# Attention scores in near and far parts of one matmul tiling, with masks, norm steps and V's copy moved between engines

### What does this kernel compute?

```python
mod = (silu(c) @ wmod).reshape(4, 6, 1, 128)          # shifts, scales, gates; gates kept at least 0.25 in size
h = layernorm(x) * (1 + ca) + sa
q, k, v = h @ Wq.T, h @ Wk.T, h @ Wv.T                # 16, 4, 4 heads of 64
scores = 30.0 * tanh((q . k / 8) / 30.0)
mask = (j <= i) & (j > i - 128)                       # each query sees 128 keys
x = x + ga * ((softmax(where(mask, scores, -1e30)) @ v) @ Wo.T)
h = layernorm(x) * (1 + cb) + sb
# each token goes to its best of 8 experts (up to 512 tokens each), times its gate
out = x + gb * gate * (relu(h_e @ W1[e] + b1[e]) @ W2[e] + b2[e])
```

### Which lines change?

- The probabilities of a tile are kept in another order. For each half of 64 keys the 64 queries of the other half (far) and those of its own half (near) lie apart. For far queries it is known for the whole block which tile's key counts, so far scores are computed once, straight into `own`, from the right tile. Only the near half is computed twice and merged: the merge, the mask and the masked copy go from 1024 to 512 columns.
- All score, sum and value matmuls of the tiles have the form 64 rows by 32 columns. A score call goes from 16 to 24 matmuls, a later tile's sums and values from 36 to 64. `sums` is now part of `attend`, which does the near sums, the far values and the far sums; `correct`, a call of its own that the schedule puts at some distance, does the rest. The sums take two banks where they took one.
- The DMA that put VM together is gone, with VM. V's copy out of PSUM moves from ScalarE to VectorE, V's differences from GpSimd to VectorE.
- The mask is a product with a 0/1 table on GpSimd where it was an affine select there. The second norm's first step moves from VectorE to ScalarE, its last two from VectorE to GpSimd, except for the last four tiles, which VectorE does in two joined steps. The naming of rows and the rounding of slots move from GpSimd to VectorE. The marks (`mark`, one-hot of the expert) stay on GpSimd but for some late tiles.
- The bank table and the order of calls on all engines are new.

The diff, without the bank table and the lists of calls:

```diff
+        NEAR, NEAR_KEPT = slice(REP * HALF, 3 * REP * HALF), slice(0, 2 * REP * HALF)
+        def near(a):
+            return slice((1 - a) * REP * HALF, (2 - a) * REP * HALF)
+        def far(a):
+            return slice(a * REP * HALF, (a + 1) * REP * HALF)
...
-            def mix_v(t):
-                if first(t):
-                    return
-                sp.wait_ge(v_kept, t // 2 + 1)
-                if t >= VM_RING:
-                    sp.wait_ge(pv_done, t - VM_RING + 1)
-                for half, tile in enumerate((t, t - 1)):
-                    sp.dma_start(VM[HALVES[half], t % VM_RING, :], V[HALVES[half], tile % V_RING, :]).then_inc(mixed_in[t % VM_RING], 16)
...
                     pe.matmul(dst, XL[:, k % 2, tok], WvH[:, :], start=False, stop=False)
                     last = pe.matmul(dst, XH[:, k % 2, tok], WvL[:, :], start=False, stop=True)
                 last.then_inc(v_projected, 1)
-                freed[n] = v_kept, k + 1
+                freed[n] = vd_done, later_tiles(2 * k + 1) + 1
             def project_q(k, g):
...
                 def q(a, lo, hi):
                     return Q[HALVES[a], k % Q_RING, h * REP:(h + 1) * REP, j * P + lo:j * P + hi]
-                def keys(a, tile, lo, hi):
-                    at = tile % 2 * P
-                    return K[HALVES[a], tile // 2 % K_RING, h, at + lo:at + hi]
+                def keys(a, tile, lo):
+                    at = tile % 2 * P + lo
+                    return K[HALVES[a], tile // 2 % K_RING, h, at:at + B]
+                def heads(at):
+                    return at.rearrange("p (r n) -> p r n", n=HALF)
+                if not first(t):
+                    n, ps = take_two("before", t, h)
+                for lo in range(0, P, B):
+                    there = HALF - lo // HALF * HALF
+                    for a in range(2):
+                        pe.matmul(heads(own[lo:lo + B, a, far(a)]), keys(a, t if first(t) or lo < HALF else t - 1, lo),
+                                  q(a, there, there + HALF), start=True, stop=True, tile_position=(HALF * a, lo))
+                for lo in range(0, P, B):
+                    here, from_ = lo // HALF * HALF, 0 if first(t) else lo % HALF
+                    for a in range(2):
+                        last = pe.matmul(heads(own[lo:lo + B, a, near(a)])[:, :, from_:HALF], keys(a, t, lo),
+                                         q(a, here + from_, here + HALF), start=True, stop=True, tile_position=(HALF * a, lo))
                 if first(t):
-                    for half in range(2):
-                        for a in range(2):
-                            last = pe.matmul(own[HALVES[half], a, :].rearrange("p (r n) -> p r n", n=P),
-                                             keys(a, t, half * HALF, (half + 1) * HALF), q(a, 0, P), start=True, stop=True)
                     last.then_inc(scored, 1)
                     return
-                n, ps = take_two("before", t, h)
-                for lo in range(0, P, B):
+                for lo in (B, 3 * B, 0, 2 * B):
+                    here, to = lo // HALF * HALF, lo % HALF + B
                     for a in range(2):
-                        pe.matmul(own[lo:lo + B, a, :].rearrange("p (r n) -> p r n", n=P)[:, :, lo:P], keys(a, t, lo, lo + B),
-                                  q(a, lo, P), start=True, stop=True, tile_position=(HALF * a, lo))
-                for lo in range(P - B, -1, -B):
-                    for a in range(2):
-                        last = pe.matmul(ps[lo:lo + B, a, :].rearrange("p (r n) -> p r n", n=P)[:, :, 0:lo + B],
-                                         keys(a, t - 1, lo, lo + B), q(a, 0, lo + B), start=True, stop=True,
-                                         tile_position=(HALF * a, lo))
+                        last = pe.matmul(heads(ps[lo:lo + B, a, near(a)])[:, :, 0:to], keys(a, t - 1, lo),
+                                         q(a, here, here + to), start=True, stop=True, tile_position=(HALF * a, lo))
                 last.then_inc(scored, 1)
                 freed[n] = freed[n + 1] = merged, merges(t, h)
+            def near_p(p, t, g, half):
+                return p[HALVES[half], (2 * t + g // 2) % P_RING, (1 + g % 2) * REP * HALF:(2 + g % 2) * REP * HALF]
+            def near_m(t, g, half):
+                return PM[HALVES[half], (2 * t + g // 2) % P_RING, g % 2 * REP * HALF:(g % 2 + 1) * REP * HALF]
+            def far_p(t, g, half):
+                return PR[HALVES[half], (2 * t + g // 2) % P_RING, 3 * (g % 2) * REP * HALF:(3 * (g % 2) + 1) * REP * HALF]
             def attend(t):
-                n, ps = take_two("pv", t)
-                def out_of(c, x, g):
-                    return ps[32 * g:32 * g + 32, c, x * 2 * P:(x + 1) * 2 * P].rearrange("p (r n) -> p r n", n=HALF)
-                def probabilities(p, rows, g, c):
-                    return p[rows, (2 * t + g // 2) % P_RING, g % 2 * REP * P:(g % 2 + 1) * REP * P].rearrange(
-                        "p (r n) -> p r n", n=P)[:, :, HALVES[c]]
-                if t % 2 == 0:
-                    pe.wait_ge(v_kept, t // 2 + 1)
-                if first(t):
-                    pe.wait_ge(masked, 2 * t + 2)
-                else:
-                    pe.wait_ge(exped, 2 * t + 2)
-                    pe.wait_ge(mixed_in[t % VM_RING], 32 * mixes(t))
-                for x in range(2):
-                    for c in range(2):
-                        v = V[:, t % V_RING, :] if first(t) else VM[:, t % VM_RING, :] if c else V[:, (t - 1) % V_RING, :]
-                        for g in range(KV):
-                            d = slice(g * D + 32 * x, g * D + 32 * x + 32)
-                            last = pe.matmul(out_of(c, x, g), v[:, d], probabilities(PM if first(t) else PR, slice(0, P), g, c),
-                                             start=(x == 0), stop=(x == 1 and first(t)), tile_position=(0, 32 * g))
-                if not first(t):
-                    pe.wait_ge(masked, 2 * t + 2)
-                    pe.wait_ge(vd_done, later_tiles(t) + 1)
-                    for x in range(2):
-                        for g in range(KV):
-                            d = slice(g * D + 32 * x, g * D + 32 * x + 32)
-                            for c in range(2):
-                                last = pe.matmul(out_of(c, x, g), VD[HALVES[c], t % VD_RING, d], probabilities(PM, HALVES[c], g, c),
-                                                 start=False, stop=(x == 1), tile_position=(HALF * c, 32 * g))
-                last.then_inc(pv_done, 1)
-                freed[n] = freed[n + 1] = scaled, 2 * t + 2
-            def sums(t):
-                n, ps = take("sums", t)
+                n, sm = take_two("sums", t)
                 if first(t):
                     pe.wait_ge(masked, 2 * t + 2)
                 else:
                     pe.wait_ge(exped, 2 * t + 2)
                 for g in range(KV):
-                    p = (PM if first(t) else PR)[:, (2 * t + g // 2) % P_RING, :]
-                    last = pe.matmul(ps[32 * g:32 * g + 32, :], ones32[:, :], p[:, (g % 2) * REP * P:(g % 2 + 1) * REP * P],
-                                     start=True, stop=True, tile_position=(0, 32 * g))
+                    for half in range(2):
+                        last = pe.matmul(sm[32 * g:32 * g + 32, half, near(half)], ones32[HALVES[half], :],
+                                         near_m(t, g, half) if first(t) else near_p(PR, t, g, half),
+                                         start=True, stop=first(t) and half == 0, tile_position=(HALF * half, 32 * g))
+                last.then_inc(near_summed, 1)
+                m, ps = take_two("pv", t)
+                if t % 2 == 0:
+                    pe.wait_ge(v_kept, t // 2 + 1)
+                for x in range(2):
+                    for g in range(KV):
+                        d = slice(g * D + 32 * x, g * D + 32 * x + 32)
+                        for half in range(1 if first(t) else 2):
+                            last = pe.matmul(out_of(ps, 1 - half, x, g), V[HALVES[half], (t - half) % V_RING, d], far_p(t, g, half),
+                                      start=(x == 0), stop=False, tile_position=(HALF * half, 32 * g))
+                last.then_inc(far_done, 1)
+                pe.wait_ge(near_summed, t + 1)
+                for g in range(KV):
+                    for half in range(1 if first(t) else 2):
+                        last = pe.matmul(sm[32 * g:32 * g + 32, 1 - half, near(1 - half)], ones32[HALVES[half], :], far_p(t, g, half),
+                                         start=False, stop=True, tile_position=(HALF * half, 32 * g))
                 last.then_inc(summed, 1)
-                freed[n] = sums_turned, t + 1
+                freed[n] = freed[n + 1] = sums_turned, t + 1
+                freed[m] = freed[m + 1] = scaled, 2 * t + 2
+            def correct(t):
+                ps = bank["pv", t]
+                pe.wait_ge(far_done, t + 1)
```

(245 more changed lines are left out.)

1305 lines of the change are left out of this document (578 added, 727 removed).

### What did one profiled run look like?

One profiled execution on the slowest core, in us unless ns is written; L12 is line 12 of the kernel. 1 busy time (PEld: TensorE's weight loads), 2 busy tenths in 40 slices (PEclk: granted clock), 3 DMA queues, 4 the chain that ended last, 5 costly groups with the idle time before them and its releaser, 6 DMA issues. The chain is left out here.

```text
span 437.8 us, 15112 instructions
## 1 busy us (share of the span) xinstructions
PE 418.3 (96%) x5676; PEld 302.2 (69%) x5676; DVE 288.8 (66%) x884; ACT 296.9 (68%) x541; POOL 311.4 (71%) x496
## 2 busy tenths in 40 slices
PE   8989999999999999999999999999998998999992
PEld 4846666757676767576777767777664664789992
DVE  6485567666867686668585857676777665386751
ACT  4897676878695959776877787777677433645540
POOL 4267565758496979787979795889889974266663
PEclk9999999999999999999999999999999999999997
DMA  8087603000111020111212210302041152695010
GB/s 248 7 285 264 220 1 87 8 14 9 32 27 52 25 87 15 39 34 68 65 36 51 88 50 1 98 22 98 22 123 33 38 182 91 206 371 194 31 43 29
DMA packets 33023, 37.15 MB, mean 85 GB/s; under 512 B 3650, under 2 KB 29255, under 8 KB 32952
## 3 DMA queue, kind: packets, MB, share of 16 engines
q1 hardware_dynamic: 29448, 27.43, 20.4%
q0 software_dynamic: 3072, 8.37, 5.2%
q10 hardware_dynamic: 432, 0.40, 0.4%
HBM read 15.69 MB, written 16.91 MB: 74 GB/s over the span
## 5 line engine op out<-in xcount | busy, mean ns | idle before, releaser
L1352 DVE COPY_PREDICATED own<-before,turns 128x1024 f32<-128x1024 uint32 x56 | 68.5, 1223 | 52.0 <-PE turns L489 51.8
L988 ACT ACTIVATE PR<-own 128x1024 f32<-128x1024 f32 x64 | 65.7, 1027 | 33.6 <-DVE own L1352 32.2
L1996 POOL TENSOR_TENSOR OL<-O,OH 128x512 fp32r<-128x512 f32 x64 | 82.3, 1289 | 2.4 <-PE turns L530 1.1
L1987 POOL TENSOR_SCALAR_AFFINE_SELECT PM<-PR 128x1024 f32<-128x1024 f32 x64 | 69.7, 1098 | 17.0 <-ACT PR L994 16.6
L994 ACT ACTIVATE PR<-PR 128x1024 f32<-128x1024 f32 x64 | 67.1, 1054 | 0.1
L485 PE MATMUL own<-Q,K 64*32 64x128 f32 (+3 forms) x896 | 58.2, 436 | 1.7 <-ACT PR L988 1.4
L489 PE MATMUL turns<-Q,K 64*32 64x256 f32 (+3 forms) x896 | 57.7, 429 | 0.0
L1385 DVE TENSOR_TENSOR O<-turns,R 128x512 f32<-128x512 f32 x64 | 42.2, 685 | 11.4 <-PE turns L530 10.5
L2041 POOL DMA_INDIRECT sorted_rows<-PAY,slot_i x32 | 34.0, 1064 | 15.3 <-issue 10.2
L1001 ACT ACTIVATE OH<-O 128x512 fp32r<-128x512 f32 x64 | 40.0, 629 | 4.9 <-DVE O L1385 4.9
L489 PEld LDWEIGHTS turns<-Q,K 64*32 64x32 f32 x896 | 36.4, 107 | 9.3
(11 more groups left out here) (207 smaller groups left out, 1074.6 us busy)
## 6 DMA issues: line engine op xcount, KB each, us to landing
sorted_rows<-empty_row SPq DMA_DIRECT2D x8, 776.0 KB, 6.9
VM<-V SPq DMA_DIRECT2D x56, 64.0 KB, 2.4
out_dram<-PAY SPq DMA_DIRECT2D x32, 64.0 KB, 2.0
w_stage<-w_dram SPq DMA_DIRECT2D x8, 256.0 KB, 2.9
PR<-sorted_rows SPq DMA_DIRECT2D x2, 776.0 KB, 9.6
x_sb<-sorted_rows SPq DMA_DIRECT2D x2, 776.0 KB, 11.2
x_sb<-x_dram SPq DMA_DIRECT2D x3, 512.0 KB, 5.0
O<-w_dram SPq DMA_DIRECT2D x4, 256.0 KB, 3.8
```

The costliest lines, as they stand in the source:

```text
L988: act.activation(pr, own[:, :, :].rearrange("p a n -> p (a n)"), ACT.Tanh, scale=SCORE_SCALE).then_inc(tanhed, 1)
L1352: dve.copy_predicated(own[:, :, :].rearrange("p a (r n) -> p (a r) n", n=P), before[:, :].bitcast(U32).unsqueeze(1).to_broadcast([P, 2 * R ...
L1987: pool.affine_select(out=PM[:, u % P_RING, :].rearrange("p (r n) -> p r n", n=P), in_=PR[:, u % P_RING, :].rearrange("p (r n) -> p r n", n ...
L1996: pool.tensor_tensor(OL[:, t % 2, :, half], O[:, t % 2, :, half], OH[:, t % 2, :, half].bitcast(F32), ALU.subtract).then_inc(ol_done, 1)
```

### What were the times without the change?

| | before |
|---|---|
| time, median of 3 runs | 442.94 us (442.23 to 443.9) |
| the profiled execution, its time and its span | 439.5 us, 437.8 us |
| TensorE busy | 418.3 us, 96% |
| VectorE busy | 288.8 us, 66% |
| ScalarE busy | 296.9 us, 68% |
| GpSimd busy | 311.4 us, 71% |
| TensorE matmul instructions | 5676 |
| V's half tiles moved by DMA (VM), issues | 56 |

### Faster or slower?

Run time went down by 1.1%.

The kernel after took 436.88 us (median of 4 runs, 434.65 to 437.98) beside 442.59 us (441.42 to 443.9) for the kernel before: a ratio of 0.9893, 95% interval 0.9845 to 0.9942, so 1.1% faster, 5.7 us. 436 us was predicted.

A forecast was written before the change was run, and what follows sets the result against it. TensorE, busy 39.94 of 40 us mid-kernel, was taken as the bound. Score calls 5.6 us plus one tiling 3 to 5 us, called 9 at most, counted as about 7 for added instructions: 436 us, range 427 to 447.

The forecast's parts named there:

- the shorter merge: VectorE, off the path: merge halves from 1.22 to about 0.65 us, 56 times, some 32 us less on VectorE.
- Evener pieces in the score calls: TensorE score calls: 640 columns at the correction's dense rate take 1.11 us, not 1.21; 0.10 us won 56 times, 5.6 us.
- Changes of form: TensorE attention: one tiling avoids some 0.12 us between value and correction matmuls and the like before sums; 3 to 5 us.
- 9 at most: Prediction's upper bound in us for the score-call and one-tiling gains together, before allowing for more instructions.
- something for more instructions: TensorE: gain counted as about 7 us, since score-call instructions go from 32 to 48, a tile's attention from 72 to 128.
- moving masks, norm steps and V's copy between engines: VectorE, ScalarE, GpSimd: 8 to 13 us spare in 40, so moved work matters only if it makes one late.
- The mask went to 1.30 us as estimated: GpSimd: mask as a 512-column product priced at 1.29 us against 1.10, 12 us more in all, held by spare time.
- The fear that 0.028 us for an instruction was a floor of issue: Rival on TensorE: issue floor makes a score call 1.34 us, kernel near 450 us; overall chance of slower 0.20.

### Why the time was predicted right and the sum was not

**The largest single cause that a run isolates is the shorter merge, which the prediction put off the path.** VectorE's merge of the scores of two tiles went from 1.22 to 0.69 us in 56 calls, and the prediction counted this as relief of an engine with time to spare, because TensorE was busy 39.94 of 40 us in the middle. In the old kernel, with nothing changed but the merge cut to 512 columns (half the heads' scores stay unmerged), the time fell by 1.4% (0.9859, 0.9805 to 0.9913), 6.2 us: as much as the whole change gives (0.9893, 0.9845 to 0.9942). From the other side, the new kernel with each merge done twice took 451.38 us, 16 us more. The step that failed is the reading of a busy share as proof that an engine waits for nothing. With the double merge TensorE's weight loads waited 12.7 us for the merge itself (1.2 us in the new kernel), since the banks with the earlier tile's scores come free only with it, and 5.4 us for GpSimd's mask (1.9 us). The mask was late because GpSimd's fixed order waits for small VectorE steps that stand behind the merges. Such waits are some tenths of a microsecond each, and they lie partly under the modelled ends of the matmuls ahead, so the busy share hides them. That these are also the ways in which the merge of 1.22 us held up the old kernel isn't shown: there the rows of the weight loads' waits for other engines hardly moved when it was cut (27.0 and 24.8 us). What would have hinted at it in the profile before is ScalarE's 32.2 us of waiting for the merge.

Where the time went, by the starts of the out projections in one profiled execution of each kernel (us):

| kernel | up to the first | first to last | behind the last |
|---|---|---|---|
| before | 50.1 | 302.4 | 85.3 |
| before, half the merge | 47.2 | 299.3 | 85.2 |
| after | 54.7 | 294.4 | 83.7 |
| after, each merge twice | 57.0 | 310.5 | 84.2 |
| after, transfers spread out | 48.4 | 296.6 | 83.7 |

So the change won 8.0 us in the stretch where the blocks repeat, of which the shorter merge gives 3.1 in the old order, and lost 4.6 us before it.

**Evener pieces in the score calls were to give 5.6 us; they gave none.** The prediction divided 640 columns by the rate of the correction and took the missing 0.10 us of a 1.21 us call for the pieces of unequal length. In the new kernel the call with even pieces takes 1.24 us when a 128x128 projection follows and 1.08 us when a 64x32 group follows. The difference is the change of form behind the call, which 47 of 64 calls still have. From the first out projection to the last, the score calls came to 68.0 us before and 66.7 after, 1.3 us less.

**Changes of form were priced about right, at 0.12 us, and are real.** One small 128x32 matmul in the middle of each of 56 score calls cost 11.9 us over the same matmul in the 64x32 form, 0.21 us for the way in and back; a 128x128 one cost 12.5 us, 0.22 us. The Trainium skill, "TensorEngine Tiling (Array Packing)", Key Properties, says that "Changing tiling mode (not just tile) drains the TensorE", and gives no price. By that rule the trace agrees: the sixteen matmuls ahead of such a change hold TensorE 0.60 us instead of 0.43. The change took the number of changes from 160 to 106. At 0.21 us a pair that is 5.7 us, an estimate. The prediction had 3 to 5 us for sums, values and corrections; in the same stretch these went from 103.7 to 101.8 us, 1.9 us less. The greatest part of the 8.0 us, 4.8, lies in the 128x128 work and the waits around it (130.7 and 125.9 us), for which the sum had no term; the shorter merge alone takes 2.3 of them. How the rest divides between fewer changes of form and less waiting in the new order was not tested.

**Something was given back, which the prediction had not seen.** At 49 us TensorE stood 3.2 us inside a score call with no wait for anything the profile shows, and ran at the lower clock soon after. In the kernel before, each pair of clears of the row buffer (776 KB each) stood between small transfers that waited for V; with those gone, SyncE sends all eight clears and a load of x sooner and closer together. With the last of them held back to 64 us the stop moved to 71 us; with one sent per tile and no other change, the stop vanished and the kernel took 430.92 us (0.9782, 0.9755 to 0.981). That is 4.9 us. That the transfers hold up the fetching of TensorE's instructions is inferred, and the trace supports it: the instruction queue shows a packet at 39.75 us and the next only at 50.00, as the train of transfers ended, and TensorE went on 2.6 us later; with the transfers held back, packet and stop moved together.

Put together, from ratios at 440 us: the merge alone 6.2 us, all the rest of the change without the stop 3.4 us more (0.9859 to 0.9782), and 4.9 us given back by the stop, which leaves the measured 1.1%. The 3.4 us hold the 5.7 of the forms, less about 2 us for which no run was made. The merge's gain was measured in the old order of calls and may differ in the new one, so this division is a reckoning and not a measurement. One place where the new order loses is a score call at 206.71 us in its trace, with a gap of half a microsecond inside (1.71 us where 1.24 would do).

**So the total was right in part by luck.** The prediction took about 7 us: 5.6 for even pieces and 3 to 5 for the forms, which is 8.6 to 10.6 and not the "9 at most" that it wrote, less something for more instructions. The 5.7 us measured are two gains, of which it had the smaller, and a loss that it did not have.

**What held:** for moving masks, norm steps and V's copy between engines no run was made; the traces show no great cost, but TensorE's weight loads wait for the mask 1.9 us where it was 0.9. The mask went to 1.30 us as estimated, and GpSimd stayed at 312 us. The fear that 0.028 us for an instruction was a floor of issue did not come true: 48 matmul instructions fit into a 1.08 us score call, 0.023 us each.

### What carries over to other kernels?

A busy share of 99% doesn't show that a pipelined engine waits for nothing. Before a shorter step on another engine is called free or useless, follow who waits for it (the waits of the weight loads show more than those of the matmuls), for what it frees as well as for what it computes, and test it by cutting or doubling that step alone. Group matmuls of one tiling form, since each trip into another form and back cost 0.21 us here. When small waits are taken out of a queue of large transfers, look at what now runs together.

### What did the runs show of the hardware?

- A change of the form of matmul, in and back, costs 0.21 to 0.22 us of TensorE, with 128x32 as much as with 128x128, even for one matmul of 8 columns. The same matmul in the neighbours' form delays the next by 0.03 us.
- TensorE can stand for 3.2 us (2.8 with the transfers held back) in the middle of a group of matmuls while a train of large DMA transfers runs or has just run. In both kernels the instruction queue shows no packet for some 10 us before, and TensorE went on 2.6 and 2.7 us after the next one. Eight clears of 776 KB sent at one per tile cause no such stop.
- After the stop at 49 us 128x128 matmuls of 256 columns followed each other at 0.21 us instead of 0.12 until about 56 us, with a granted clock of 0.83 in the mean from 50 to 60 us.
